# Attention 1: sums of probabilities of four heads in one group of matmuls, with seven buffers of probabilities and a new order of steps

## The chip, the core and the metric

The kernel runs on one core of a Trainium2 chip. Its engines work side by side and meet only at semaphores: TensorE (PE; its weight loads are listed apart as PEld), VectorE (DVE), ScalarE (ACT), GpSimd (POOL) and SyncE (SP), which issues DMAs. The metric is the device time of one execution in microseconds (us), lower being better.

## The reference

The input x has 8 batches of 256 rows of 128 numbers. Four sublayers follow one another, each added to its input and normalized:

```
x = layernorm(x + attention0(x))   # 16 heads of 8, positional encoding, own layernorm inside
x = layernorm(x + moe(x))          # 8 experts, the best 2 by a softmax of the router
x = layernorm(x + attention1(x))   # 16 heads of 64, latent keys and values, rotary, causal
x = layernorm(x + grouped_mlp(x))  # one pair of matrices for each batch
```

The change lies in attention 1. For every head h:

```
scores = q k^T / 8, masked where key > query
probs  = exp(scores) / sum over keys of exp(scores)
out_h  = probs v_h ;  attention1 = concat(out_h) wo^T
```

The kernel computes exp(scores - max) without the division, multiplies it with the latent values, and divides by the row sums later.

## The kernel before

One program is written for each engine. The work of a batch is split into chains: chain 0 (projections of attention 0), 1 (its scores and products), 5 (its output and layer norm), 2 (the experts and the projections of attention 1), 3 (scores, exponentials and products of attention 1), 4 (its normalization, the output product, the last sublayer and the store), and w (constant weights). On each engine the table `ORDER` says, one digit a step, which chain takes its next step. Every engine runs its steps strictly in this order, so a step whose semaphore has not come holds up all steps behind it. Several batches are under way at once.

Attention 1, chain 3, for one batch:

- PE computes the scores of each head once for the maximum (L1132). DVE masks them and takes the maximum (L827).
- PE computes the scores again, transposed, keys on partitions and queries on columns (L1152 to L1154, in two banks of PC used in turn). ACT takes the exponential of 384 columns (L595) into one of four buffers `Pr3[:, h % 4]`. POOL clears what the mask excludes on the diagonal blocks (L465).
- Behind the scores of heads 3, 5, 7 and so on, PE takes a pair of heads p: four products with the latent values (L1166) into columns 0 to 255 of the bank PCo, the two heads on two halves of 64 output partitions; then the sums (L1172) into columns 256 to 383. A sum is a matmul whose stationary side `pairsel` (32 columns) has ones in the column of this pair, so that the sums of all pairs land on different rows and zeros are added elsewhere. A tile of 32 output partitions holds one head of the pair (hh) and one half of the queries (q). The causal mask leaves three blocks of (keys k, queries q): (0,0), (0,1), (1,1). This makes six matmuls a pair: tiles 0 and 64 get one each, tiles 32 and 96 two each.
- ACT copies all 384 columns from PCo to OL (L602); POOL adds the 128 columns of sums to `ssum` (L474, or copies them for the first pair, L476). PE may write PCo again for the next pair only when the copy is done.
- Chain 4: DVE takes the reciprocal of `ssum` (L840), splits it, PE spreads it over the rows (L1187), DVE multiplies (L854), PE applies the output product (L1196).

A matmul on fp32 data is two instructions in the trace: six matmuls stand there as x12, four as x8.

Of the kernel before, what the change touches and what calls it, by code (L numbers as in the profile page):

```python
# [11 lines left out]
ACT = mybir.ActivationFunctionType  # L12
AX = mybir.AxisListType

B, S, D = 8, 256, 128
P = 128
T = S // P
H = 16
# [15 lines left out]
    "pe": "00011111111111111110w01w011111111111111111111ww111w151ww115w11w151ww1151w1151w10011101121112122111221111"  # L34
           "12212211221112151221152121512551101011102122212211111221111121211111111111152112111113352333333225111122"
           "33112233152233520233022310223321133131313213222333322333322133322333113213221112233114311341311413413531"
           "44445133221522343224331225322315221102103133133110313331331333123322233332233311223113221111111121142421"
           "41114221133431313435422342231152233114242132235322352353100313323313223213313323231332323133311232033132"
           "31223311331131221141143113111432111411124121151141353145412115532211332241022014322313123333313033332313"
           "22323332323331232313312123111112124111123341114133114313315122354441412233112233252331223342243122332313"  # L40
           "13133333123223233132323331221333132253151111111331143113133111111113341245242433434334225335352532332343"
           "22423232332233322332333333232223332232222424224243323234434343223222233232323323234234333333323222223332"
           "33333222333333333333333344444334334334333333344333333333333333333334444444444",
    "dve": "w0011111111111111111www0w0111155511511115111111515555555050222222222222222222221115155215112511251511210"
           "21501215152252225222522252111111155253323333223223222521212122122511233123311235532331350255255502225222"
           "22222222222222422424334324343343525252321222241445243323312434524311235132154351114012115215555111205222"
           "22222222224444224422224222323232232223135523454423141213325434244352433315223535120152515122125521221522"
           "12112221102233322422422423224324223223434211551513511541324413124515523132153412334354422105455112105222"
           "22222222224442243434333223223552522452321212222114233423341233423313244425411142211212222122212212112225"
           "54544353335335554335442245552332322222424232325323522343254552555424454524522222222222242224422244224224"  # L50
           "23232223232222223324343242433233323233344422422422222222222233333333444444433333333434444444444444444444"
           "44444",
    "act": "000ww0w0w1011111111111111111ww1ww01w01110111211222111112211221221221222222000221111121111121111211111222"
           "22222222220202231223302133113131231233333233332332333312321122311121111112222242222222202033333033333333"
           "31232333323333121311231111112211122111211222222242222222003332333233333233332333332303332231221111121111"
           "11112112112122222420220222333333033332313233332333312331332113111221112111211111222222222242232233233333"
           "33323233332333323332313211111111111111111122222232332433222323233223332233233333323233323222222222222222"
           "22222432333333323233233323332333233333333334333333333333333333334",
    "pool": "w0wwwww000w0w0005522220022220252252002222202522332332533333333233332332333323300242222202425333323333335"
           "33333333233332332200224222242202533333333332533332333332333323220024202522243323333353333333323333233332"  # L60
           "32022242222334233233333333333233332333233255242335332234323532333233232333333333232222242222223323334333"
           "332333233323332333334333343333333333333333333344",
    "sp": "000000000w00w0000002222222200002222222240000222222224022222002022040002222222242222222242222222242222222"
# [13 lines left out]
def build(nc, a, out):  # L77
    ctx = ExitStack()
    with ctx:
# [77 lines left out]
        Pr3 = sb("Pr3", [P, 4, 384])  # L157
        OL = sb("OL", [P, (H // 2 + 1) * S])
# [26 lines left out]
        ones_row = sb("ones_row", [1, P])  # L185
# [182 lines left out]
        def _(pool):  # L368
# [88 lines left out]
            def chain3():  # L457
                for b in range(B):
                    for h in range(H + 3):
                        if h < H:  # L460

                            yield
                            pool.wait_ge(probs3, upto(b, H, h + 1))
                            diagonal = Pr3[:, h % 4, :].rearrange("p (a n) -> p a n", n=P)[:, 0:3:2, :]
# [832 lines left out]
```

## Time and profile before

| | |
|---|---|
| median of 3 runs | 687.99 us (684.33 to 688.36) |
| the profiled execution, its own time | 688.23 us |
| its span, first to last instruction | 686.3 us |
| PE busy | 600.0 us, 87% |
| DVE, ACT, POOL busy | 484.7, 318.0 and 268.2 us |
| mean granted clock of TensorE | 0.949 of full speed |

The page of the profile shows busy shares, 40 slices of the span, the chain of work that ended last, and the costliest groups of instructions. A PE matmul's duration contains its way through the pipeline: successive matmuls overlap, so what one costs the engine is read from the distance between starts in the timeline, not from its duration.

### The profile page before, as it was taken

The numbers are of one execution on the slowest core, as the hardware profiler recorded it, in microseconds if no ns is written. First come the engines' busy times: TensorE is split into PE (matmuls) and PEld (weight loads), VectorE is DVE, ScalarE is ACT, GpSimd is POOL, SyncE is SP. The second block draws the span as 40 slices with busy tenths as digits, with TensorE's granted clock in tenths as the row PEclk, the third lists the DMA queues.
The fourth block names the chain that finished last, engine by engine and source line by source line (L and its number), as shares of the span: only waits on it lengthen the run. The fifth ranks groups of instructions, "written<-read, shape, count | busy, mean of one in ns | idle before, by whom it ended". The sixth has DMA issues, their size and how long they took to land.

```text
span 686.3 us, 16448 instructions
## 1 busy us (share of the span) xinstructions
PE 600.0 (87%) x6324; PEld 448.5 (65%) x6324; DVE 484.7 (71%) x1494; ACT 318.0 (46%) x666; POOL 268.2 (39%) x437
## 2 busy tenths in 40 slices
PE   2589999889999999999999999999999879966964
PEld 1126677457877876787768776886588658745644
DVE  3542748989678978799869786979774688765222
ACT  1054373723764466545663565456526425630420
POOL 3540123412571366245613561256115533650421
PEclk9999999978999999999999999999999979996975
DMA  4792040580355024700850337005500072172000
GB/s 105 216 401 75 4 104 9 140 233 2 75 152 157 3 63 118 210 10 14 220 149 2 76 100 215 2 9 158 151 2 9 32 218 59 41 217 60 9 1 8
DMA packets 37245, 65.68 MB, mean 96 GB/s; under 512 B 4264, under 2 KB 27984, under 8 KB 35824
## 3 DMA queue, kind: packets, MB, share of 16 engines
q1 hardware_dynamic: 35392, 54.78, 29.4%
q0 software_dynamic: 1776, 9.87, 3.9%
q8 instruction: 50, 0.82, 0.5%
q14 instruction: 27, 0.22, 0.1%
HBM read 44.18 MB, written 20.45 MB: 94 GB/s over the span
## 4 chain that ended last, share of the span: by engine, by line
PE 67%; DVE 15%; issue 7%; ACT 4%; POOL 4%; DMA 3%; SPq 1%; POOLq 0%; DVEq 0%; ACTq 0%
PE PB L1043 9%; PE PCo L1166 7%; PE PB L1086 7%; PE PCo L1196 5%; PE PCo L1172 5%; PE PAo L1001 5%; PE PA L983 4%; DVE PC L827 4%; PE PC L1152 3%; PE PC L1154 3%; PE PC L1153 3%; PE PA L965 3%; PE PC L1132 2%; ACT Pr L531 2%; PE PAo L1013 2%
## 5 line engine op out<-in xcount | busy, mean ns | idle before, releaser
L680 DVE TENSOR_REDUCE mx<-PA 128x2 f32<-128x512 f32 x128 | 84.8, 683 | 35.6 <-PE PA L965 34.3
L827 DVE CUSTOM_DVE_ANT_0 PC<-PC,c_future 128x128 f32<-128x128 f32 (+1 forms) x256 | 84.5, 384 | 20.8 <-PE PC L1132 20.5
L531 ACT ACTIVATE Pr<-PA 128x512 f32<-128x512 f32 x128 | 71.3, 600 | 16.6 <-PE PA L983 16.5
L451 POOL TENSOR_TENSOR ysum<-ysum,y 128x256 f32<-128x256 f32 x56 | 41.2, 735 | 84.1 <-ACT y L562 84.1
L595 ACT ACTIVATE Pr<-PC 128x384 f32<-128x384 f32 x128 | 62.2, 492 | 24.5 <-PE PC L1154 21.7
L1086 PE MATMUL PB<-c_w,hT 128*128 128x128 f32 x512 | 70.8, 282 | 1.0 <-ACT y L562 0.6
L1086 PEld LDWEIGHTS PB<-c_w,hT 128*128 128x128 f32 x512 | 63.8, 196 | 4.5 <-issue 2.0
L562 ACT ACTIVATE y<-PB,cw 128x128 f32<-128x128 f32 x128 | 40.0, 364 | 57.8 <-PE PB L1086 34.5
L1153 PE MATMUL PC<-KQ 128*128 128x256 f16 (+1 forms) x256 | 63.3, 247 | 0.0
L1152 PE MATMUL PC<-KQ 128*128 128x256 f16 (+1 forms) x256 | 61.1, 248 | 1.6 <-issue 1.3
L465 POOL TENSOR_SCALAR_AFFINE_SELECT Pr<-Pr 128x256 f32<-128x256 f32 x128 | 51.9, 413 | 26.6 <-ACT Pr L595 22.3
L965 PE MATMUL PA<-Km,Q 96*128 96x256 f16 x256 | 50.5, 297 | 12.3 <-DMA Q<-q_rows 8.3
L1166 PE MATMUL PCo<-Pr,lat 128*64 128x256 f32 (+1 forms) x512 | 55.7, 338 | 5.1 <-ACT OL L602 2.6
L1154 PE MATMUL PC<-MT,c_i 128*128 128x256 f16 (+1 forms) x256 | 56.9, 248 | 0.0
L553 ACT ACTIVATE hT<-PB 128x512 f32<-128x512 f32 x56 | 33.5, 598 | 50.2 <-PE PB L1043 49.9
L602 ACT COPY OL<-PCo 128x384 f32<-128x384 f32 x64 | 30.6, 478 | 53.1 <-PE PCo L1172 51.2
L983 PE MATMUL PA<-Q,Km 128*128 128x256 f16 x256 | 46.1, 287 | 9.1 <-ACT Pr L531 7.5
L810 DVE TENSOR_TENSOR rot<-PB,c_cos 128x512 f32<-128x512 f32 x56 | 38.3, 684 | 18.5 <-PE PB L1043 18.4
L744 DVE SCALAR_TENSOR_TENSOR hT<-hT,PB 128x512 f32<-128x512 f32 x56 | 38.2, 682 | 15.4 <-ACT hT L553 15.3
L1043 PE MATMUL PB<-x12s,w1s 128*128 128x256 f16 x336 | 48.1, 281 | 1.0 <-DVE hT L744 0.9
L1166 PEld LDWEIGHTS PCo<-Pr,lat 128*64 128x64 f32 x512 | 31.8, 136 | 24.6 <-issue 8.8
L1132 PE MATMUL PC<-KQ 128*128 128x128 f16 (+1 forms) x256 | 39.7, 259 | 4.4 <-DVE mx L827 4.0
(204 smaller groups left out, 1278.2 us busy)
## 6 DMA issues: line engine op xcount, KB each, us to landing
KQ<-q_heads SPq DMA_DIRECT2D x64, 256.0 KB, 5.1
k_heads<-khl SPq DMA_DIRECT2D x16, 512.0 KB, 4.3
q_heads<-qhl SPq DMA_DIRECT2D x16, 512.0 KB, 4.0
KQ<-k_heads SPq DMA_DIRECT2D x16, 512.0 KB, 4.5
Km<-k_rows SPq DMA_DIRECT2D x8, 512.0 KB, 5.0
Km<-k_rows SPq DMA_DIRECT2D x8, 256.0 KB, 5.6
KQ<-in_W POOLq DMA_DIRECT2D x1, 2048.0 KB, 13.2
rot<-in_W2T POOLq DMA_DIRECT2D x1, 2048.0 KB, 16.6
```

Of the source, the lines that this page charges most:

```text
L531: s.activation(Pr[:, h % 8, :], PA[:, h % 2, :], ACT.Exp, scale=SCALE0).then_inc(probs, 1)
L595: s.activation(Pr3[:, h % 4, :], PC[:, h % 2, 0:384], ACT.Exp, scale=SCALE1).then_inc(probs3, 1)
L680: v.reduce_max(mx[:, :, h], PA[:, h % 2, :].rearrange("p (t k) -> p t k", t=T), AX.X).then_inc(smax_read, 1)
L827: i = v.tensor_tensor_reduce(PC[:, h % 2, ks], PC[:, h % 2, ks], c["future"][:, ks], -1.0, 3e38, ALU.add, ALU.min, mx3[:, t, h:h + 1])
L965: i = mm(PA[:, h % 2, t * S:(t + 1) * S], Q4[0:96, b % 2, h // 4, t * P:(t + 1) * P], Km[0:96, b % 2, h // 4, h % 4, :], start=True, stop= ...
L983: i = mm(PA[:, h % 2, k * S:(k + 1) * S], Km[:, b % 2, h // 4, h % 4, k * P:(k + 1) * P], Q4[:, b % 2, h // 4, :], start=True, stop=True)
L1043: i = mm(region, w[:, wp], x[:, xp], start=wp + xp == 0, stop=xp == 1)
L1086: i = mm(PB[:, 1, t * D:(t + 1) * D], hT[:, (e - 1) % 2, f, t * P:(t + 1) * P], c["w2"][:, e - 1, f, :], start=f == 0, stop=f == 1)
L1152: mm(region, KA[:, h, k * P:(k + 1) * P], QH[:, h, q], start=True, stop=False)
L1153: mm(region, KA[:, h, k * P:(k + 1) * P], QL[:, h, q], start=False, stop=False)
L1154: i = mm(region, i16[:, h:h + 1].to_broadcast([P, P]), MT[:, q], start=False, stop=True)
L1166: mm(PCo[64 * hh:64 * hh + 64, k * P:S], lat[:, b % 3, k], Pr3[:, (2 * p + hh) % 4, k * S:k * S + S - k * P], start=k == 0, stop=k == 1, t ...
```

## The change

- The sums of two pairs (four heads) are made together, behind the products of the odd pair: three blocks, and in each block two pairs times two heads, so twelve matmuls where there were two times six.
- For the odd pair the query halves are swapped between the tiles (`(q + pp) % 2`). Each of the four tiles of 32 output partitions then gets three matmuls. Chain 4 reads the reciprocals with the same swap (its table index `n`).
- ACT copies 256 columns of PCo for an even pair and 384 for an odd one. POOL adds sums once for two pairs. DVE's wait for the sums counts 4 a batch instead of 8.
- The probabilities of four heads must outlive the odd pair's step: `Pr3` has seven buffers instead of four. The exponential of head h from 7 on waits for the pair that frees its buffer. To make room, `OL` is shorter and `ones_row`, used once with the constant weights, lies in `ssum`.
- `ORDER` is new on all five engines, with as many steps as before on each except POOL, which has 32 fewer.

```diff
-        Pr3 = sb("Pr3", [P, 4, 384])
-        OL = sb("OL", [P, (H // 2 + 1) * S])
+        Pr3 = sb("Pr3", [P, 7, 384])
+        OL = sb("OL", [P, H // 2 * S + P])
...
-        ones_row = sb("ones_row", [1, P])
+        ones_row = ssum[0:1, :]
...
-                        if h < 3 or h % 2 == 0:
+                        if h < 5 or h % 4 != 1:
                             continue
...
-                        if k:
-                            pool.wait_ge(sums3_added, upto(b, H // 2, k))
+                        if k > 1:
+                            pool.wait_ge(sums3_added, upto(b, H // 4, k // 2))
...
-                            if h >= 4:
-                                act.wait_ge(pv3, upto(b, H // 2, h // 2 - 1))
-                            s.activation(Pr3[:, h % 4, :], PC[:, h % 2, 0:384], ACT.Exp, scale=SCALE1).then_inc(probs3, 1)
+                            if h >= 7:
+
+                                act.wait_ge(pv3, upto(b, H // 2, (h - 7) // 4 * 2 + 2))
+                            s.activation(Pr3[:, h % 7, :], PC[:, h % 2, 0:384], ACT.Exp, scale=SCALE1).then_inc(probs3, 1)
...
-                            if k:
-                                act.wait_ge(sums3_added, upto(b, H // 2, k))
-                            s.copy(OL[:, k * S:(k + 1) * S + P], PCo[:, 0:S + P]).then_inc(pv3_kept, 1)
+                            if k and k % 2 == 0:
+                                act.wait_ge(sums3_added, upto(b, H // 4, k // 2))
+                            n = k % 2 * P
+                            s.copy(OL[:, k * S:(k + 1) * S + n], PCo[:, 0:S + n]).then_inc(pv3_kept, 1)
...
-                            for k, q in ((0, 0), (0, 1), (1, 1)):
-                                for hh in range(2):
-                                    r, o = 32 * (2 * hh + q), (k + q) * P
-                                    i = mm(PCo[r:r + 32, S:S + P], c["pairsel"][:, p], Pr3[:, (2 * p + hh) % 4, o:o + P],
-                                           start=k == 0, stop=k == q, tile_position=(0, r))
+                            if p % 2:
+
+                                for k, q in ((0, 0), (0, 1), (1, 1)):
+                                    for pp in range(2):
+                                        for hh in range(2):
+                                            r, o = 32 * (2 * hh + (q + pp) % 2), (k + q) * P
+                                            i = mm(PCo[r:r + 32, S:S + P], c["pairsel"][:, p - 1 + pp], Pr3[:, (2 * (p - 1 + pp) + hh) % 7, o:o + P],
+                                                   start=q == 0, stop=k == 1, tile_position=(0, r))
                             i.then_inc(pv3, 1)
...
-                                    n, o = (2 * hh + q) * (H // 2) + 2 * k + pp, (T * pp + q) * P
+                                    n, o = (2 * hh + (q + pp) % 2) * (H // 2) + 2 * k + pp, (T * pp + q) * P
```

Where the order moved is seen best in what each engine issues. TensorE at the end of the last batch's attention 1, before (a row is a run of like matmuls; L1166 are products with the latent values, L1172 the sums):

```order
1755 L1152 MATMUL PC<-KQ 128x128
1756 L1153 MATMUL PC<-KQ 128x128
1757 L1154 MATMUL PC<-MT,c_i 128x128
1758 L1166 MATMUL PCo<-Pr,lat 64x256 x2
1759 L1166 MATMUL PCo<-Pr,lat 64x128 x2
1760 L1172 MATMUL PCo<-Pr,c_pairsel 32x128 x6
1761 L1166 MATMUL PCo<-Pr,lat 64x256 x2
1762 L1166 MATMUL PCo<-Pr,lat 64x128 x2
1763 L1172 MATMUL PCo<-Pr,c_pairsel 32x128 x6
```

The same place of the changed kernel, where two lines more make the products L1168 and the sums L1177:

```order
1722 L1154 MATMUL PC<-KQ 128x128
1723 L1155 MATMUL PC<-KQ 128x128
1724 L1156 MATMUL PC<-MT,c_i 128x128
1725 L1168 MATMUL PCo<-Pr,lat 64x256 x2
1726 L1168 MATMUL PCo<-Pr,lat 64x128 x2
1727 L1168 MATMUL PCo<-Pr,lat 64x256 x2
1728 L1168 MATMUL PCo<-Pr,lat 64x128 x2
1729 L1177 MATMUL PCo<-Pr,c_pairsel 32x128 x12
```

The even pair has lost its six sums, and the odd pair has twelve; the number of matmuls is the same.

TensorE where attention 1 of the sixth batch ends and the seventh batch's projections (L1043 with wk and wq) and the eighth batch's router (L1061) stand, before:

```order
1408 L1166 MATMUL PCo<-Pr,lat 64x256 x2
1409 L1166 MATMUL PCo<-Pr,lat 64x128 x2
1410 L1172 MATMUL PCo<-Pr,c_pairsel 32x128 x6
1411 L1043 MATMUL PB<-x12s,wq 128x256 x12
1412 L1166 MATMUL PCo<-Pr,lat 64x256 x2
1413 L1166 MATMUL PCo<-Pr,lat 64x128 x2
1414 L1172 MATMUL PCo<-Pr,c_pairsel 32x128 x6
1415 L1043 MATMUL PB<-x12s,wk 128x256 x12
1416 L1043 MATMUL PB<-x12s,wq 128x256 x12
1417 L1187 MATMUL PCo<-ssplit,c_both 64x128 x8
1418 L928 MATMUL PB<-c_ident,x 128x128 x2
```

The same end in the changed kernel (L1045 are projections and the experts' first product, L930 a transpose, L1063 the router):

```order
1383 L1154 MATMUL PC<-KQ 128x128
1384 L1155 MATMUL PC<-KQ 128x128
1385 L1156 MATMUL PC<-MT,c_i 128x128
1386 L1168 MATMUL PCo<-Pr,lat 64x256 x2
1387 L1168 MATMUL PCo<-Pr,lat 64x128 x2
1388 L930 MATMUL PB<-c_ident,x 128x128 x2
1389 L1063 MATMUL PB<-c_router,x12T 128x8 x2
1390 L1045 MATMUL PB<-x12s,w1s 128x256 x6
1391 L1045 MATMUL PA<-x12s,w1s 128x256 x6
1392 L1168 MATMUL PCo<-Pr,lat 64x256 x2
1393 L1168 MATMUL PCo<-Pr,lat 64x128 x2
1394 L1177 MATMUL PCo<-Pr,c_pairsel 32x128 x12
```

The last two projections have moved up between the scores, and the eighth batch's router and first expert stand ahead of the last pair instead of behind it.

## Rows read from the trace of the kernel before

**Rows 1.** The page: busy time of the engines, 40 slices, the chain that ended last.
```profile
PE 600.0 (87%) x6324; PEld 448.5 (65%) x6324; DVE 484.7 (71%) x1494; ACT 318.0 (46%) x666; POOL 268.2 (39%) x437
...
PEclk9999999978999999999999999999999979996975
...
PE 67%; DVE 15%; issue 7%; ACT 4%; POOL 4%; DMA 3%; SPq 1%; POOLq 0%; DVEq 0%; ACTq 0%
```

**Rows 2.** Busy time by stretch: bounds, PE, PEld, DVE, ACT, POOL, clock, DMA share, GB/s.
```profile
180.00:250.00 70.00, 69.08 (x809) 54.11 (x806) 56.17 (x183) 38.15 (x84) 33.51 (x56) 1.00 0.35 95
250.00:320.00 70.00, 67.94 (x776) 53.03 (x775) 59.12 (x186) 38.94 (x85) 31.34 (x50) 1.00 0.35 96
320.00:395.00 75.00, 72.46 (x826) 56.79 (x825) 61.53 (x199) 42.64 (x89) 34.08 (x57) 1.00 0.39 105
395.00:465.00 70.00, 68.51 (x784) 52.62 (x784) 55.88 (x171) 39.24 (x83) 28.68 (x48) 0.98 0.28 79
465.00:535.00 70.00, 65.48 (x738) 50.23 (x736) 49.47 (x176) 35.72 (x75) 29.76 (x50) 0.98 0.28 78
```

**Rows 3.** Groups of instructions by line, with busy time and mean ns.
```profile
L1172 PE MATMUL PCo<-Pr,c_pairsel 128*32 128x128 f32 x768 | 41.2, 281 | 0.0
...
L602 ACT COPY OL<-PCo 128x384 f32<-128x384 f32 x64 | 30.6, 478 | 53.1 <-PE PCo L1172 51.2 <-POOL ssum L474 1.6
...
L474 POOL TENSOR_TENSOR ssum<-ssum,OL 128x128 f32<-128x128 f32 x56 | 25.5, 456 | 35.3 <-ACT OL L602 35.1
...
L567 ACT COPY x12T<-PB 128x256 f32<-128x256 f32 x8 | 3.1, 386 | 0.0
```

**Rows 4.** Timeline of TensorE, one pair of the last batch: start, us, work.
```profile
642.09 0.64 PE L1172 MATMUL PCo<-Pr,c_pairsel 128*32 128x128 f32 x12
642.66 0.28 PE L1152 MATMUL PC<-KQ 128*128 128x256 f16 x1
```

**Rows 5.** Timeline of TensorE in the constant weights: four tiles, fp32, 128 columns.
```profile
76.78 1.08 PE L919 MATMUL PC<-rot,khl 128*32 128x128 f32 x32
77.79 0.42 PE L922 MATMUL PC<-Pr,ones_row 1*32 1x128 f32 x8
```

**Rows 6.** Timeline of TensorE, 32 matmuls on four tiles, fp16.
```profile
66.92 0.63 PE L1028 MATMUL PAo<-c_i_unit,rsplit 128*32 128x128 f16 x32
67.47 0.38 PE L906 MATMUL PC<-rot,KQ 128*128 128x128 f32 x1
```

**Rows 7.** What TensorE waited for between 535 and 565 us: total, times, longest.
```profile
PE PB L1043 <- DVE rot L814: 4.6, 3, 3.0
PE PB L928 <- DVE rot L815: 2.2, 1, 2.2
```

**Rows 8.** Busy time by stretch, as rows 2, at the lower clock and just before.
```profile
142.10:148.90 6.80, 6.44 (x56) 3.15 (x55) 5.07 (x19) 0.71 (x2) 0.00 (x0) 0.50 0.82 263
551.70:561.90 10.20, 7.87 (x54) 4.80 (x54) 7.48 (x16) 3.41 (x7) 4.24 (x2) 0.50 0.97 266
545.00:551.70 6.70, 2.38 (x26) 1.62 (x19) 6.63 (x12) 1.59 (x3) 3.76 (x3) 1.00 0.29 99
```

**Rows 9.** Timeline of TensorE, pairs of the seventh batch that wait.
```profile
604.28 0.87 PE L1166 MATMUL PCo<-Pr,lat 128*64 128x256 f32 x8 [0.47 <-ACT OL L602]
...
608.00 0.87 PE L1166 MATMUL PCo<-Pr,lat 128*64 128x256 f32 x8 [1.18 <-ACT OL L602]
...
610.88 0.87 PE L1166 MATMUL PCo<-Pr,lat 128*64 128x256 f32 x8 [1.43 <-POOL Pr L465]
```

**Rows 10.** The chain that ended last, the last two pairs: start, us, work.
```profile
656.99 0.60 PE PCo L1172 x12
...
657.61 0.49 ACT OL L602
658.09 0.14 issue
658.23 0.87 PE PCo L1166 x8
```

More of the change, by code:

```diff
@@ L33 @@
 ORDER = {
[L34 to L43, printed above, removed]
@@ L53 @@
[L53 to L58, printed above, removed]
@@ L59 @@
[L59 to L63, printed above, removed]
+    "pe": "000111111111111101101ww0111111111111111111111www111w511w51w511w51151w101w011ww01122221112112111112111112"
+           "11111121112511225121521215151122102101021122121121121112211211121111111111121521125223323233232331225112"
+           "25332323315323321323313313333330131301312322021333113221133212311113232111113111211122111435241243444443"
+           "22133232331333422331422331232351333225113215531133101301233230332231331131212311111321211113211121113311"
+           "12311251231332235333232345225335211020323231223310422324144444311333312412423333213333332132331133122131"
+           "32231131123221111221331112211134223314232141351242113145444332235112323553233140401333313013313133333311"
+           "23222333332233322313221111111211242141123311432331111112233113125112522331153431223132231322123113343314"
+           "21411222455112241141111133333322111133333333322133332113332231133111312235434433242542424224223352234223"
+           "34235533333233222333332233322333332233332222322332332323422323422422324332334334434232332222334422223333"
+           "33333333333333333333333344433434334334343333344333333333333333333334444444444",
@@ new lines @@
+    "act": "000w0w0w0w111111111111111111ww1w00ww02221211111121121111111211221222222220200221111111211211111112112122"
+           "22222222222222232333333333303303232013331121133321131132311111211321122122222242222223333223233303023323"
+           "03313113121311311211311132311113312232232222222020222202223333324233333333323133311321313132313112232211"
+           "11211212211221222222222400333330333333333232333332333231231111112211221112111112122122222222222333332211"
+           "24111111323333311113332333333133323211312211122222222222242223333323323333233332333332333223222322222222"
+           "22222223233334223333332333333233333333333334333333333333333333334",
@@ new lines @@
+    "pool": "0w00wwww00www0005522020222052252222002222222203323353323333533332333233223002422222334323202335333335332"
+           "32332333002322205222522243333433333332333323332323222002224202343335332333335333332333223222022222232333"
+           "42524333335332333333332322224222223333435333323332333352323332222222224333322334333233333233333343333433"
+           "3333333333333344",
+    "sp": "0000000000w00w000002222222200002222222240000222222220000422222222040002222222222242222242222222222222422"
@@ L838, in chain4 @@
                     yield
-                    dve.wait_ge(sums3_added, upto(b, H // 2))
+                    dve.wait_ge(sums3_added, upto(b, H // 4))
                     link(v.reciprocal(ssum[:], ssum[:]))
```

24 lines of the change are left out of this document (12 added, 12 removed).

## The prediction

> **What bounds the kernel now.** I read the page first. TensorE is busy 87% of the span and makes up 67% of the chain that ended last, against 15% for VectorE, 4% for ScalarE and 4% for GpSimd [rows 1]. Then I cut the span into stretches. Between 180 and 535 us, where six batches go through attention 1, TensorE is busy 343.5 of 355 us, the sum of the five rows, and VectorE, the next engine, at most 59.1 of 70 (84%) [rows 2]. So in half of the program hardly anything but TensorE's own work sets the time, and a microsecond taken from it there should come back as a microsecond. Third, the groups by line: the sums are 768 instructions and 41.2 us busy [rows 3], but matmuls overlap, so their price is taken from starts. One pair's sums start at 642.09 and the next scores start at 642.66: 0.57 us a pair [rows 4], 36.5 us for 64 pairs. That is the pot from which the change takes.
>
> **What the sums cost afterwards.** Six matmuls on four tiles of 32 output partitions: two tiles get one matmul, two tiles get two. In fp32 a matmul is two instructions, so the busiest tile has four passes of 128 columns. If the tiles run side by side, the price is four passes and a fixed part. The trace holds a case that is nearly the new form: the constant weights run 32 instructions of the same shape on four tiles, eight a tile, from 76.78 to 77.79, 1.01 us [rows 5]. From 0.57 us for four passes [rows 4] and 1.01 for eight [rows 5], a pass costs 0.11 us and the fixed part is 0.13. The new group of twelve matmuls gives every tile three, six passes: 0.13 + 6 x 0.11 = 0.79 us, where two pairs cost 1.14. **Gain 0.35 us for four heads**; of it 0.22 is two passes fewer, since the idle halves of two rounds are now filled, and 0.13 is the fixed part paid once.
>
> What is that fixed part? Here it is what stands between two kinds of work on a differently divided array. The Trainium skill (TensorEngine Tiling (Array Packing), Key Properties) says that changing the tiling mode, not merely the tile, drains TensorE; by that rule the even pair goes from 64-wide products straight to full-width scores and saves the second of three switches. The rows agree as far as they show a constant beside the passes.
>
> Bounds for this term. From above: both fixed parts gone, 0.48 us. From below: the step from products to scores costs a fixed part of its own that I have not counted, so only 0.22 us is gained. I take 0.35, because the products already carry such a step at their end, towards the sums, within their own time. With 32 groups: 11.2 us, between 7.0 and 15.4.
>
> **What of it is on the path.** Not all. At the end of the sixth batch's attention 1, TensorE waits three times for VectorE's rotary products, 4.6 us in all, and 2.2 us once more [rows 7]: shorter sums there only lengthen the wait. In the seventh batch TensorE waits 0.47, 1.18 and 1.43 us at three pairs, for ScalarE's copy and GpSimd's masking [rows 9]. I drop one group in each place, 2 x 0.35. **30 groups, 10.5 us.** The last batch's pairs stand on the chain one after another [rows 10] and count fully.
>
> **ScalarE.** 32 of 64 copies shrink from 384 columns, 478 ns, to 256, for which the same copy elsewhere takes 386 ns [rows 3]: 2.9 us off an engine busy 46%. Hidden under TensorE, except where the copy itself is the link: the last even pair's copy, 0.49 us, stands between sums and products [rows 10]. Gain 0.1 us.
>
> **GpSimd.** 32 additions fewer at 456 ns [rows 3], 14.6 us off an engine busy 39% [rows 1]. Between 594 and 611 us the masking stands behind additions and the split of keys and queries, and TensorE waits for it or for the copy behind it [rows 9]. There three or four additions fall away, 1.4 to 1.8 us. I count nothing, as it is the same wait from which I dropped a group; it could give 1 us.
>
> **Buffers and waits.** Four heads' probabilities now live until the odd pair's step, behind the scores of head 4m + 5. The exponential of head 7 waits for pair 1, that of head 11 for pair 3. In TensorE's own order pair 1 stands ahead of the scores of head 6, so it is done before the scores of head 7 exist: the new wait ends before the one that it stands beside. Behind ScalarE's waiting step lie its copies and other chains' exponentials, and none is held. What hides this wait is the fixed place of the pair's step; if it came later, TensorE would lack scores to work on. The odd pair's sums last 0.79 instead of 0.57 us and its copy comes 0.2 us later, which the next pair's products see only behind two heads' scores. The smaller store of OL, the shared row of ones and the swapped table index: nothing, they add no instruction.
>
> **VectorE.** Unchanged work. Its 59.1 us of 70 would become 59.1 of 68.6 [rows 2], 86%: it does not become the bound.
>
> **The new order.** Each engine has the same steps as before, bar GpSimd's 32, and the batches overlap as before; the rows of the order differ in detail. One place promises something. Before, TensorE was busy 2.38 of 6.7 us from 545.0 and was then granted the lower of its two levels, 1.2 GHz (0.50), for 10.2 us [rows 8]; the changed order puts both late projections between scores and the eighth batch's router and first experts ahead of the last pair. If all of that hole closed it would give 6.8 us of waits [rows 7] and half of the 7.87 us of work at the lower clock, 3.9 [rows 8], so 10.7 us at most. The same can be lost elsewhere, since 355 us with 11.5 us of idle time [rows 2] leave little to improve and much to spoil. I set it at nothing and let the range carry it.
>
> **Sum.** The profiled execution took 688.23 us, 0.24 above the median of 687.99, so the two can be used alike. 688.2 - 10.5 - 0.1 = **677.6 us**.
>
> **Rivals.**
>
> *The new order gives part back.* TensorE's steps wait somewhere that they did not. For: the order is new throughout and holds every engine to it; a single missed meeting like that at 545 us costs up to 3.0 us [rows 7]. Against: overlap and length are the same, and the shorter work leaves every other engine more slack. Price 4 to 8 us: 682 to 686. Chance 0.18.
>
> *Sums are priced by the instruction, not by the pass.* Twelve instructions in 0.57 us are 0.048 us each; 24 would cost 1.14 again, nothing is gained, and the time is about 688. The Trainium skill (TensorEngine Tiling (Array Packing), Instruction Overhead) gives each matmul an overhead of some 60 cycles and advises against dividing what is already small; by it nothing is gained, as the number of matmuls stays. As an estimate from that page, 24 x 25 ns would be 0.6 us before and after. Against: 32 fp16 instructions on four tiles took 0.55 us (66.92 to 67.47), 0.017 each [rows 6], and 32 of this very shape took 1.01, 0.032 each [rows 5]; both are below 0.048. Chance 0.04.
>
> *The gain is hidden behind other engines.* Only the stretch of rows 2 pays, with attention 1 of five batches and little more, and the tail waits on transfers and GpSimd: 20 groups x 0.35 = 7 us, or with the lower bound 5 us: 681 to 683. For: the waits of rows 7 and 9. Against: the last batch's eight pairs are all on the chain. Chance 0.08, and it borders on the forecast.
>
> *Slower: the lower clock.* Place: from 535 us on, where batches run out and TensorE already ran at half clock after a stretch of little work [rows 8]. Work at the lower level takes twice as long, so half of what is done there is lost. A stretch like that at 142 us, 6.44 us of work [rows 8], costs 3.2 us. To cancel the gain and be 1% slower takes 17 to 18 us, so some five more such stretches: 695 or more. For: TensorE has less work and the same waits. Against: in the full stretches the clock is 0.98 to 1.00 [rows 2], and 1 to 2% less work does not change that. Chance 0.05.
>
> **Chances.** Forecast 0.65 (671 to 681). A change under 1%, 6.9 us, is about what a measurement of this kernel cannot tell from none. Within it lie the first three rivals, 0.30: 681.1 to 694.9. Of the forecast's own cases a few end just above 681; of the hidden-gain cases a few end below; I let these cancel. Faster by over 1%: 0.65. Same: 0.29. Slower: 0.06. The range reaches down to 670, the full gain with most of the hole at 545 us closed, and up to 685, into the order's giving back; beyond it I leave about 0.06 below and 0.13 above.
>
> **What would show it.** The start of the twelve sums and the start of what follows 0.79 us apart; 0.9 or more would mean a fixed part that I missed, 1.14 the price by instruction. The even pair's products followed by scores after 0.80 us as now. Copies of an even pair near 386 ns. TensorE busy some 10 us less, with its idle time near the present 86 us: if busy time falls and idle time rises by as much, the order or another engine has taken the gain. The lower clock in no more slices than before. The forecast is wrong if the waits between 180 and 535 us grow past the present 11.5 us by more than a few.

## The result, and where the time went

The changed kernel takes 667.88 us, the median of 4 runs (665.80 to 669.54), against 688.17 us for the kernel before (684.33 to 689.00, 4 runs): a ratio of 0.973 with a 95% interval of 0.967 to 0.979. It is 20.3 us faster by the medians, and between 14 and 23 us by the interval, where the prediction had 10.6; it lies 2.1 us below the range. The profiled execution took 669.50 us. A ratio, here and below, leaves out runs in a kernel's slower state, more than 1.5% above its fastest run (two of the new sums in the old order, three of those with tiny fillers), while a median has all runs, so the quotient of two medians can differ from the ratio by up to 0.5%.

First the span and the granted clock of both kernels, before and then after:

```profile
core 0: 686.3 us, clock 0.949
```

```profile
core 0: 667.7 us, clock 0.968
```

The page of the changed kernel, the lines that answer to [rows 1]:

```profile
PE 579.9 (87%) x6324; PEld 438.4 (66%) x6324; DVE 486.1 (73%) x1494; ACT 314.6 (47%) x666; POOL 255.2 (38%) x405
...
PEclk9999999789999999989999999999998999997997
...
PE 66%; DVE 20%; ACT 6%; issue 3%; DMA 3%; SPq 1%; POOL 1%; POOLq 0%; DVEq 0%; ACTq 0%
```

TensorE is busy 20.1 us less, with the same 6324 matmul instructions; its idle time, span less busy, went from 86.3 to 87.8 us. GpSimd has 32 instructions and 13.0 us less. But 20.1 us less busy time is not 20.1 us less work: the clock rose too, and work at the lower of the two levels (1.2 instead of 2.4 GHz) takes nearly twice as long: in the trace of before the matmuls of the output product (L1196) start every 112 ns at the upper level and every 213 ns at the lower. So I list the stretches at which the granted clock was 0.50 and take their sum, ten stretches before and seven after (columns of the sum as in rows 2: time, then the busy time of each engine):

```profile
sum 69.60, PE 49.09 PEld 36.11 DVE 35.14 ACT 10.26 POOL 8.21; mean PE 4.91 PEld 3.61 DVE 3.51 ACT 1.03 POOL 0.82
```

```profile
sum 42.90, PE 30.82 PEld 23.50 DVE 26.54 ACT 6.28 POOL 2.54; mean PE 4.40 PEld 3.36 DVE 3.79 ACT 0.90 POOL 0.36
```

TensorE worked 49.1 us at half clock before and 30.8 us after. Half of each, 24.6 and 15.4 us, is by estimate what the lower clock cost. Now every span can be split in three: TensorE's idle time, the lower clock's cost, and what is left, **the work at full clock**.

| span | = work | + idle | + lower clock |
|---|---|---|---|
| before 686.3 | 575.4 | 86.3 | 24.6 |
| after 667.7 | 564.5 | 87.8 | 15.4 |
| difference -18.6 | -10.9 | +1.5 | -9.2 |

The prediction had the first difference (11.2 us for 32 groups) and none of the last.

Each row is one execution, so the differences carry some noise. Worked out in the same way, the work at full clock is 562.6 to 567.1 us in the nine kernels of this document that have the new sums as changed, and 574.0 to 576.8 in the four that have the old ones: the saving is near 10 us, good to some 2. The lower clock varies too. In the later sets the kernel before had a median clock of 0.954 and not the 0.949 of its profiled execution, which is about 7 us less time at the lower level and some 2 us less cost; so perhaps 2 of the 9.2 us belong to that execution and not to the change.

Where the lower clock went is seen at 545 us, the place of [rows 8]. The same 20 us before and after:

```profile
540.00:560.00 20.00, 13.06 (x118) 8.66 (x118) 17.39 (x31) 6.96 (x12) 10.18 (x8) 0.79 0.49 135
```

```profile
540.00:560.00 20.00, 17.93 (x200) 14.00 (x198) 16.82 (x65) 11.13 (x25) 10.87 (x16) 1.00 0.85 237
```

TensorE ran 118 matmul instructions there before and 200 now, and the clock stays at the upper level. The waits of [rows 7] for VectorE's rotary products, 4.6 and 2.2 us, are gone; the longest single wait between 535 and 565 us is now this (line waited for: total, times, longest):

```profile
PE PB L1063 <- ACT x12T L542: 0.5, 1, 0.5
```

It continues later: between 600 and 640 us the kernel before has TensorE busy for 26.38 us at a clock of 0.79, the changed one for 31.31 us at 0.87.

```profile
600.00:640.00 40.00, 26.38 (x243) 19.06 (x241) 22.85 (x89) 8.60 (x18) 12.77 (x20) 0.79 0.44 123
```

```profile
600.00:640.00 40.00, 31.31 (x354) 22.85 (x351) 19.03 (x87) 11.03 (x25) 9.11 (x23) 0.87 0.18 52
```

The full stretch of [rows 2], on the other hand, became worse. The five rows of before add up to 343.5 us of 355; after:

```profile
180.00:535.00 355.00, 335.05 (x3833) 261.32 (x3833) 290.64 (x919) 191.26 (x411) 143.51 (x224) 0.99 0.33 91
```

The idle time there rose from 11.5 to 20.0 us, in many small waits of which these are the largest:

```profile
PE PC L1134 <- DVE mx L829: 3.2, 7, 1.4
PE PB L1045 <- DVE hT L746: 3.2, 6, 1.1
PE PCo L1192 <- DVE OL L856: 2.4, 4, 0.9
```

The sums themselves, in TensorE's timeline (start, us, work), against [rows 4]:

```profile
629.18 0.86 PE L1177 MATMUL PCo<-Pr,c_pairsel 128*32 128x128 f32 x24
629.98 0.28 PE L1154 MATMUL PC<-KQ 128*128 128x256 f16 x1
```

Twelve matmuls (24 instructions) take 0.80 us from start to start; 0.79 was forecast. This holds throughout: 28 of the 32 groups take 0.792 to 0.795 us, and before 57 of the 64 pairs took 0.574 to 0.578 (the others are mostly followed by a wait or by other work).

### The profile page after: what moved, and what is told of

The parts are those of the page before. It is cut to its first block, busy times and chain, and to the rows that moved or that the text cites. A ratio compares the mean times of both kernels' runs of the same rounds, so it can differ in the third digit from the quotient of the medians.

```text
span 667.7 us, 16328 instructions
## 1 busy us (share of the span) xinstructions
PE 579.9 (87%) x6324; PEld 438.4 (66%) x6324; DVE 486.1 (73%) x1494; ACT 314.6 (47%) x666; POOL 255.2 (38%) x405
## 4 chain that ended last, share of the span: by engine, by line
PE 66%; DVE 20%; ACT 6%; issue 3%; DMA 3%; SPq 1%; POOL 1%; POOLq 0%; DVEq 0%; ACTq 0%
PE PB L1045 10%; PE PCo L1168 7%; PE PB L1088 6%; DVE PC L829 5%; PE PCo L1201 5%; PE PAo L1003 5%; PE PA L985 4%; PE PC L1154 4%; PE PA L967 3%; PE PCo L1177 3%; PE PC L1156 3%; PE PC L1155 3%; PE PAo L1039 2%; DVE hT L746 2%; PE PAo L1015 2%
## 5 line engine op out<-in xcount | busy, mean ns | idle before, releaser
L829 DVE CUSTOM_DVE_ANT_0 PC<-PC,c_future 128x128 f32<-128x128 f32 (+1 forms) x256 | 84.1, 387 | 13.7 <-PE PC L1134 13.5
L967 PE MATMUL PA<-Km,Q 96*128 96x256 f16 x256 | 48.7, 292 | 13.2 <-DMA Q<-q_rows 8.2
L1168 PE MATMUL PCo<-Pr,lat 128*64 128x256 f32 (+1 forms) x512 | 55.7, 338 | 2.9 <-ACT OL L604 1.9
L1045 PE MATMUL PB<-x12s,w1s 128*128 128x256 f16 x336 | 47.8, 280 | 7.3 <-DVE hT L746 6.4
L985 PE MATMUL PA<-Q,Km 128*128 128x256 f16 x256 | 44.6, 285 | 8.4 <-ACT Q L525 4.0
L604 ACT COPY OL<-PCo 128x256 f32<-128x256 f32 x64 | 27.3, 427 | 44.6 <-PE PCo L1177 29.5
L1168 PEld LDWEIGHTS PCo<-Pr,lat 128*64 128x64 f32 x512 | 31.7, 136 | 22.0 <-issue 6.3
L421 POOL TENSOR_TENSOR khl<-rot,khl 128x1024 f16<-128x1024 f32 x16 | 34.2, 2138 | 27.3 <-ACT khl L582 27.3
## 6 DMA issues: line engine op xcount, KB each, us to landing
rot<-in_W2T POOLq DMA_DIRECT2D x1, 2048.0 KB, 13.8
```

Of the source, the lines that this page charges most:

```text
L829: i = v.tensor_tensor_reduce(PC[:, h % 2, ks], PC[:, h % 2, ks], c["future"][:, ks], -1.0, 3e38, ALU.add, ALU.min, mx3[:, t, h:h + 1])
L967: i = mm(PA[:, h % 2, t * S:(t + 1) * S], Q4[0:96, b % 2, h // 4, t * P:(t + 1) * P], Km[0:96, b % 2, h // 4, h % 4, :], start=True, stop= ...
L985: i = mm(PA[:, h % 2, k * S:(k + 1) * S], Km[:, b % 2, h // 4, h % 4, k * P:(k + 1) * P], Q4[:, b % 2, h // 4, :], start=True, stop=True)
L1045: i = mm(region, w[:, wp], x[:, xp], start=wp + xp == 0, stop=xp == 1)
L1168: i = mm(PCo[64 * hh:64 * hh + 64, k * P:S], lat[:, b % 3, k], Pr3[:, (2 * p + hh) % 7, k * S:k * S + S - k * P], start=k == 0, stop=k == ...
```

## The experiments

Every kernel was timed beside the kernel before, whose medians in the later sets were 686.07, 686.12 and 686.47 us, 2 us below that of the first set; so up to 2 us between medians of different sets can be the set. All kernels are gathered here first; idle and lower clock are worked out from each one's profiled execution as above, which is not always near its median (that of the new order to 490 us took 691.00 us, and that of the old order to 480 us 667.55). Fillers are explained further down; in their rows TensorE counts as idle while it works on fillers alone.

| kernel | median us (range, runs) | ratio to before | idle | lower clock |
|---|---|---|---|---|
| new sums, old order | 683.14 (676.99-688.22, 10) | 0.993 [0.989, 0.998] | 89.4 | 29.2 |
| old sums, new order | 690.16 (687.72-696.11, 10) | 1.006 [1.003, 1.010] | 95.0 | 15.0 |
| no swap of halves | 675.11 (674.73-676.84, 4) | 0.983 [0.979, 0.987] | 86.1 | 15.5 |
| old order to 535 us, then new | 676.80 (674.97-679.01, 4) | 0.985 [0.981, 0.989] | 86.5 | 20.8 |
| new sums, old order, filled | 671.49 (667.28-673.57, 4) | 0.978 [0.973, 0.982] | 89.9 | 11.5 |
| new sums, new order, filled | 662.62 (662.00-663.33, 5) | 0.965 [0.963, 0.968] | 87.5 | 7.8 |
| old order to 480 us, then new | 664.57 (663.27-667.55, 4) | 0.969 [0.965, 0.972] | 80.0 | 19.6 |
| new order to 490 us, then old | 684.57 (682.91-691.09, 10) | 0.999 [0.996, 1.002] | 100.3 | 26.1 |
| old to 480, then new, filled | 662.73 (658.83-664.95, 6) | 0.967 [0.963, 0.971] | 79.7 | 12.9 |
| before, filled | 678.29 (674.96-679.14, 4) | 0.989 [0.985, 0.994] | 87.2 | 13.0 |
| old order, tiny fillers | 684.13 (675.30-687.88, 10) | 0.992 [0.987, 0.996] | 88.6 | 31.7 |
| before with seven buffers | 687.67 (682.14-689.94, 10) | 1.002 [0.998, 1.005] | 85.5 | 27.1 |

**The two halves of the change, each alone.** The changed kernel with the order table of before (GpSimd's without the steps that fell away):

```diff
 ORDER = {
-    "pe": "000111111111111101101ww0111111111111111111111www111w511w51w511w51151w101w011ww01122221112112111112111112"
+    "pe": "00011111111111111110w01w011111111111111111111ww111w151ww115w11w151ww1151w1151w10011101121112122111221111"
...
```

> The changed kernel's sums, copies, additions and seven buffers, with the order of the kernel before on all engines (GpSimd's less its 16 x 2 dropped additions). Theory A: the shorter sums give 11 us of TensorE's time, of which 10 to 11 arrive, and the new order gives the other 9 to 10: about 677.5 us, 0.985 of before. Theory B: the shorter sums, copies and additions also close the hole at 545 us by themselves, and the order matters little: 668 to 671 us. Theory C: the new order gives everything and the sums are hidden: 686 to 688 us.

And the kernel before with the changed one's table, GpSimd's with the additions of the even pairs put back:

```diff
 ORDER = {
-    "pe": "00011111111111111110w01w011111111111111111111ww111w151ww115w11w151ww1151w1151w10011101121112122111221111"
+    "pe": "000111111111111101101ww0111111111111111111111www111w511w51w511w51151w101w011ww01122221112112111112111112"
...
```

> The kernel before with the changed kernel's order (GpSimd's with the four further additions of each batch put in ahead of the masking of heads 4, 8 and 12 and at the end). Theory A: 677 to 680 us, and the two parts add up to the whole. Theory B: 686 to 690 us. Theory C: about 668 us. If both this one and the one with the old order stand at 685 or more, the two parts need each other, since each order was made for its own durations.

Measured: 683.14 and 690.16 us. No theory of the first expectation held this; nearest is the last sentence of the second. The new sums alone give 3 us by the medians (1 to 8 by the interval), the new order alone costs 4, together they give 20 (18 against the later medians of before). Neither part carries the gain by itself. The clocks of the two profiled executions:

```profile
core 0: 683.2 us, clock 0.943
```

```profile
core 0: 685.8 us, clock 0.966
```

For the new sums in the old order, at 540 us and behind it:

```profile
540.00:551.20 11.20, 4.07 (x56) 2.88 (x56) 11.06 (x20) 2.60 (x4) 6.17 (x4) 1.00 0.55 165
551.20:558.00 6.80, 6.62 (x46) 4.28 (x47) 3.60 (x9) 2.97 (x6) 2.12 (x1) 0.50 0.94 271
...
sum 77.20, PE 58.47 PEld 40.28 DVE 34.41 ACT 12.77 POOL 10.26; mean PE 4.87 PEld 3.36 DVE 2.87 ACT 1.06 POOL 0.85
```

The hole is as it was, its wait for VectorE's rotary products too:

```profile
PE PB L1045 <- DVE rot L816: 5.0, 3, 3.0
PE PB L930 <- DVE rot L817: 3.1, 1, 3.1
```

Against before, the span changes by -3.1 us: work -10.8, idle +3.1, lower clock +4.6. The saving is there, 683.2 - 89.4 - 29.2 = 564.6 us of work as in the changed kernel, but TensorE meets the same waits sooner and works more at half clock. This is one execution of each, but the clocks of all runs go the same way: a median of 0.948 against 0.954 for the kernel before in the same set. The ten runs spread widely, and with the clock: the three at 677 to 678 us had a mean clock of 0.953 to 0.958, the four above 685 us one of 0.941 to 0.943.

For the old sums in the new order the sum at the lower clock is

```profile
sum 46.40, PE 30.02 PEld 20.90 DVE 25.57 ACT 6.40 POOL 2.44; mean PE 5.00 PEld 3.48 DVE 4.26 ACT 1.07 POOL 0.41
```

so the order by itself does take 9.6 us from the lower clock's cost (24.6 to 15.0), and gives back 8.7 in idle time (86.3 to 95.0). That profiled execution, at 687.72 us and a clock of 0.966, was the quickest of the ten; the others had 0.949 to 0.961, so for them the gain of clock was smaller. Between 180 and 535 us alone it idles 26.8 us, against 11.5 before and 20.0 in the changed kernel. Two things are not separated here: GpSimd's 32 further additions stand at places that the changed kernel's order does not fix, and that order comes with seven buffers and ran here with four. Between the changed kernel and the first of these two, which has the same sums, nothing but the order differs: 1.6 us of idle time and 13.8 us of lower clock (29.2 to 15.4). That is what the new order is worth to the new sums.

**No swap of halves.** The twelve matmuls stay together, but the odd pair keeps its halves, so two tiles get four matmuls and two get two: eight passes on the busiest tile instead of six.

```diff
-    r, o = 32 * (2 * hh + (q + pp) % 2), (k + q) * P
+    r, o = 32 * (2 * hh + q), (k + q) * P
...
-    start=q == 0, stop=k == 1, tile_position=(0, r))
+    start=k == 0 and pp == 0, stop=k == q and pp == 1, tile_position=(0, r))
...
-    n, o = (2 * hh + (q + pp) % 2) * (H // 2) + 2 * k + pp, (T * pp + q) * P
+    n, o = (2 * hh + q) * (H // 2) + 2 * k + pp, (T * pp + q) * P
```

> The changed kernel without the swap of query halves for the odd pair: twelve sums in one group, but tiles 0 and 64 get two matmuls and tiles 32 and 96 four, so eight passes instead of six. If a group costs 0.13 us and 0.11 a pass, a group takes 1.01 us instead of 0.79 and the kernel 32 x 0.22 = 7 us more: 675 us. If the gain comes from grouping alone (one step between array layouts fewer, by the instruction), a group stays at 0.79 and the time at 668. If the order depends on the exact length of the sums, more than 7 us is lost.

Measured 675.11 us, 7.2 more than the changed kernel, and in the timeline

```profile
532.57 1.09 PE L1177 MATMUL PCo<-Pr,c_pairsel 128*32 128x128 f32 x24
533.60 0.28 PE L1154 MATMUL PC<-KQ 128*128 128x256 f16 x1
```

1.03 us for the same 24 instructions (1.024 to 1.027 in 29 of 32 groups). 32 x (1.03 - 0.80) = 7.4 us. So with the count of instructions held, a pass of the busiest tile costs 0.115 us; and since the step from four passes in 12 instructions (0.577) to six in 24 (0.795) costs 0.109 a pass, the doubled count adds nothing that these rows show. The 0.36 us of gain a group split as forecast: 0.23 from the swap and 0.13 (2 x 0.577 - 1.027) from paying the fixed part once. What that fixed part is, a switch between differently divided arrays or something else, no run tests.

**From where on the order matters.** Three tables joined from the old and the new: the old one up to about 535 us, the rest from the new; the same with the joint at about 480 us; and the reverse, new up to 490 us and then old. All have the new sums. TensorE's table with the joint at 480 us, in part:

```diff
 ORDER = {
-    "pe": "000111111111111101101ww0111111111111111111111www111w511w51w511w51151w101w011ww01122221112112111112111112"
...
-           "21411222455112241141111133333322111133333333322133332113332231133111312235434433242542424224223352234223"
+    "pe": "00011111111111111110w01w011111111111111111111ww111w151ww115w11w151ww1151w1151w10011101121112122111221111"
...
+           "13133333123223233132323331221333132253151111111111111211332231133111312235434433242542424224223352234223"
            "34235533333233222333332233322333332233332222322332332323422323422422324332334334434232332222334422223333"
```

> The changed kernel whose steps follow the order of before up to what had started by 535 us in the trace of before, and from there the changed order of what is left. Theory A in its narrow form: the gain of the new order lies in its last fifth, where the hole at 545 us closes and less time is spent at the lower clock (24.6 us lost to it before, 15.4 after), while its middle has more idle time than the old one (about 19 against 11.5 us between 180 and 535 us). Then this is at or under the changed kernel: 662 to 668 us. If the gain of the order is spread over the program: 673 to 677 us.

> The changed kernel in the old order up to what had started by 480 us, then the changed order of what is left. With the switch at about 535 us it took 676.8: the hole at 520 to 550 us was still there (9 us of idle time, 4.6 us lost to the clock) as its cause lies before the switch. If the hole is what the new order mends, the switch at 480 us lets it be mended: 667 to 671 us. If the gain of the order is spread over the program: 675 to 678 us.

> The changed kernel in the changed order up to what had started by 490 us in its trace, then the old order of what is left. If the hole from 540 us on and the tail make the difference: 678 to 684 us. If the gain of the order lies before 490 us: 667 to 671 us.

Measured 676.80, 664.57 and 684.57 us; the second lies below what either theory had. With the joint at 535 us the hole stays (from 534.9 to 548.6 us TensorE is busy 9.32 of 13.7 us, at 0.50), and 9 us of the gain are missing. With the joint at 480 us the median is 3.3 us below that of the changed kernel, but the kernel before was 2 us faster in that set too, and the intervals of the two ratios overlap (0.965 to 0.972 and 0.967 to 0.979). With the old order behind 490 us all of the gain is gone: a ratio of 0.999, and 100.3 us of idle time in a profiled execution that is 6 us above the median. So what the new order gives, it gives behind 480 us, where the last batches meet, while the part before it has more idle time than the old one:

```profile
180.00:535.00 355.00, 340.35 (x3922) 264.85 (x3921) 288.34 (x920) 193.41 (x415) 147.56 (x233) 0.98 0.33 91
```

With the old order up to 480 us TensorE idles 14.7 us here, with the new one 20.0.

**Does the clock follow TensorE's own activity?** If the lower clock behind a hole comes from the idleness of TensorE, matmuls that nobody reads, placed in the hole, should keep it up. Such steps were put into TensorE's order where it waits, from 537 us on with the old order (124 matmuls of 512 columns) and from 546 us with the new one (78). They write the bank PAo, which nothing reads any more once the last batch's attention 0 is done; their wait is for that:

```diff
+            def fillers():
+                for n in [3, 4, 12, 12, 1, 1, 4, 4, 9, 2, 10, 3, 3, 3, 3, 7, 1, 1, 2, 2, 12, 3, 3, 3, 3, 12, 1]:
+                    yield
+                    pe.wait_ge(res1_added, B)
+                    for _ in range(n):
+                        mm(PAo[:], i16[:], w1s[:, 0].rearrange("p e n -> p (e n)")[:, 0:512], start=True, stop=True)
...
-            in_order(ORDER["pe"], chainw=weights(), chain0=chain0(),
+            in_order(ORDER["pe"], chainf=fillers(), chainw=weights(), chain0=chain0(),
```

> The new sums with the old order, as the first experiment, and 124 matmuls of 512 fp16 columns that nobody reads, put into TensorE's waits from 537 us on, each group a little shorter than the wait that it stands in (25 of them in the hole at 537 to 551 us). The output stays the same. Theory D: what the sums gained was given back to the clock; 17.7 us were lost to work at the lower level after 537 us in the first experiment's trace, and the extra matmuls keep TensorE busy through the waits, so most of it returns: 667 to 672 us, against 683. Theory E: the clock is not what matters, the waits are; the extra matmuls then cost nothing or a little: 683 to 687 us.

> The changed kernel with 78 such matmuls in TensorE's waits from 546 us on. Theory D: 6.0 us are lost to work at the lower level after 540 us in its trace; most of it returns: 662 to 665 us. Theory E: 668 to 671 us.

Measured 671.49 us, 11.7 less than the same kernel without the fillers, and 662.62 us, 5.3 less than the changed kernel (all its runs lie below all of the changed kernel's, which were taken in another set, with the kernel before 2 us slower). Filled old order:

```profile
core 0: 668.0 us, clock 0.980
```

```profile
540.00:551.20 11.20, 9.86 (x70) 5.57 (x70) 10.50 (x19) 3.68 (x5) 5.12 (x4) 1.00 0.71 206
551.20:558.00 6.80, 6.26 (x65) 5.16 (x65) 5.65 (x34) 1.41 (x3) 1.44 (x1) 1.00 0.86 264
...
sum 26.20, PE 23.00 PEld 16.92 DVE 17.12 ACT 4.12 POOL 1.59; mean PE 3.83 PEld 2.82 DVE 2.85 ACT 0.69 POOL 0.26
```

The second row is the one that stood at 0.50 without fillers. The cost of the lower clock fell from 29.2 to 11.5 us. The filled new order is the fastest kernel of the study; its page and its sum at the lower clock:

```profile
PEclk9999999799999999989999999999997999999998
```

```profile
sum 21.70, PE 15.63 PEld 11.20 DVE 15.84 ACT 4.79 POOL 2.04; mean PE 3.91 PEld 2.80 DVE 3.96 ACT 1.20 POOL 0.51
```

**The rival: it is the issuing, not the activity.** The added steps could help by holding TensorE's queue, or by the shift that they bring. The same 124 matmuls in the same places, of 8 columns:

```diff
-    mm(PAo[:], i16[:], w1s[:, 0].rearrange("p e n -> p (e n)")[:, 0:512], start=True, stop=True)
+    mm(PAo[:, 0:8], i16[:], w1s[:, 0].rearrange("p e n -> p (e n)")[:, 0:8], start=True, stop=True)
```

> The new sums in the old order with the same 124 matmuls in the same places, but of 8 columns instead of 512. Theory D: they keep TensorE hardly busier than before, the clock falls as without them, and the time stays at 680 to 685 us. If it is the mere presence of instructions or a shift of the steps behind them that helped, it is about 671 us as with 512 columns.

Measured 684.13 us, as without any (683.14), with a sum at the lower clock of

```profile
sum 80.80, PE 63.48 PEld 45.31 DVE 37.61 ACT 13.10 POOL 9.30; mean PE 4.88 PEld 3.49 DVE 2.89 ACT 1.01 POOL 0.72
```

So it is TensorE's activity, and not the added steps. Nor do the fillers shorten the waits: with them counted as idle, idle time is 89.9 us against 89.4 without them in the old order, and 87.5 against 87.8 in the new one. All that the profiled executions gain is lower clock. The Trainium skill (TensorE: Matmul & The Clock Gate, What's actually happening) says that a monitor gates TensorE's clock by how busy it has lately been, and that activity lifts the gate; by that rule unread work in a hole pays, and the pair of filled kernels agrees, 671.49 us with long fillers against 684.13 with tiny ones. The same page of the Trainium skill (TensorE: Matmul & The Clock Gate, Terms) prices the loss at the whole throttled time times one minus the ratio, half of the time here. By that, the five unfilled kernels that have the same instructions, the new sums in five orders, would have 551.8 to 559.1 us of work at full clock; with half of TensorE's *busy* time they have 562.7 to 566.1, a spread half as wide, so the tables here count busy time.

**The kernel before, filled, and the joined order, filled.** The fillers as above, 115 of them in the kernel before (from 542 us) and 76 in the kernel with the joint at 480 us (from 543 us):

```diff
+                for n in [5, 12, 10, 1, 1, 5, 6, 2, 1, 1, 10, 3, 3, 3, 3, 6, 1, 1, 2, 2, 12, 3, 3, 3, 3, 12, 1]:
...
+                for n in [1, 1, 1, 2, 2, 6, 2, 2, 1, 7, 3, 3, 1, 1, 2, 2, 2, 12, 3, 3, 3, 3, 12, 1]:
```

> The kernel before, sums and order untouched, with 115 unread matmuls in TensorE's waits from 542 us on. Theory D: 14.8 us are lost to the lower level after 540 us in its trace, and most of it returns: 672 to 677 us. With both kernels in the old order filled, the sums should then be worth what they are worth in TensorE's work less the waits that grow, 5 to 11 us, and no longer the 3 us that were seen without the filling. Theory E (waits, not the clock): 686 to 690.

> The kernel with the switch of order at 480 us, which took 664.6, with 76 unread matmuls in TensorE's waits from 543 us on. 6.8 us are lost to the lower level after 540 us in its trace. If the two gains add: 658 to 661 us.

Measured 678.29 us: the kernel before gains 8 us by fillers alone, and its time is 1.3 us above the expected range. With fillers in both, the new sums in the old order are worth 678.29 - 671.49 = 6.8 us (8 by the two ratios) instead of 3, nearer to the 10.9 us of work that they save; and the new order is worth another 8.9 (671.49 - 662.62). The profiled executions of these two are 6.7 us apart: 3.7 of lower clock (11.5 to 7.8), 2.4 of idle time (89.9 to 87.5) and 0.6 of work, which is within its noise.

The joined order, filled, gave 662.73 us, no better than the filled new order, and its median is above what I had expected: its lower-clock stretches at 140, 150, 157, 410, 475 and 495 us lie before the first filler and remain, so that the cost of the lower clock is 12.9 us against 7.8.

**Seven buffers alone.** The kernel before with `Pr3` of seven buffers, the smaller `OL`, the shared row of ones, and nothing else:

```diff
-        Pr3 = sb("Pr3", [P, 4, 384])
+        Pr3 = sb("Pr3", [P, 7, 384])
...
-                            if h >= 4:
-                                act.wait_ge(pv3, upto(b, H // 2, h // 2 - 1))
+                            if h >= 7:
+                                act.wait_ge(pv3, upto(b, H // 2, (h - 7) // 2 + 1))
```

> The kernel before with seven buffers of probabilities instead of four and nothing else. The pair's products stand ahead of the scores that would need its buffers, so no wait of ScalarE goes away: 685 to 688 us, no difference. If the buffers had held ScalarE back: 680 us or less.

Measured 687.67 us, a ratio of 1.002 [0.998, 1.005]: nothing, as the prediction had it.

## Why the prediction was right or wrong

- **The price of the sums: right.** 0.79 us forecast for the group of twelve, 0.80 measured; 0.11 us a pass forecast, 0.115 from the run without the swap. The rival by the instruction (a time near 688 us) is excluded: 24 instructions take 0.80 us in one pattern and 1.03 in another, and never the 1.14 that it asked for. TensorE's work at full clock fell by 10.9 us, good to some 2, where 11.2 were forecast for 32 groups.
- **The even pair's products are followed by scores after 0.80 us,** as forecast; no new fixed part there.
- **Buffers, GpSimd, ScalarE: right, and small.** The buffers give nothing alone. GpSimd lost 32 instructions and 13.0 us (14.6 forecast), ScalarE 3.4 us (2.9 forecast), both off the path for the most part.
- **"I set it at nothing and let the range carry it", the new order: wrong, and this is the step that failed.** I had named the hole at 545 us and priced it at up to 10.7 us. It closed. With the order put back, the same sums take 683.14 us instead of 667.88: the term that I set at nothing measured 15 us (14 by the two ratios), more than the 10.7 that I had called the most, and by the profiled executions 13.8 us of it are lower clock and 1.6 idle time. The trace before had carried part of the price (waits of 6.8 us with 7.87 us of work at 0.50 behind them), and the changed order of steps at that very place was readable; that nothing was the likeliest value I took from not knowing where the rest would go, and that was no reason. A term with a named place, a price and a visible edit that aims at it should enter the sum at a share of its price. And I priced only one hole, while the stretch between 600 and 640 us, with a clock of 0.79 before and 0.87 after, was a second one. Which of the closed places gives how much no run separates.
- **"30 groups on the path, 10.5 us": the saving is right, the assumption under it was not.** I took the sums' gain to arrive whatever the order. In the old order 3 us of it arrived, and by the profiled executions 3.1 us of idle time and 4.6 of lower clock took the rest. With TensorE's waits filled, 7 to 8 us arrived. The hidden-gain rival named the waits, but not the clock (and its lower bound should read 20 x 0.22 = 4.4 us instead of 5, which changes nothing here).
- **The rival "slower: the lower clock" had the mechanism and the wrong sign for this change.** The new sums in front of the old order's waits came with more half-clock time (24.6 to 29.2 us of cost, and a median clock of 0.948 against 0.954). The new order more than reversed it.
- **The rival "the new order gives part back" was half right.** Between 180 and 535 us idle time rose by 8.5 us, far past the "few" that I had set as the sign of a miss; it was outweighed by what came behind it. The joint at 480 us, with 14.7 us of idle time there, suggests that some of it can be had back, but its time is not clearly lower.
- **The chance of faster, 0.65, was on the right side, in part by luck; the range ended 2.1 us too high.** With the order worth nothing, as the sum had it, the time is 683.14 us and the ratio 0.993, a change under 1%; it was the order, which the sum left out, that carried the change past 1%. The range would have held the time if its lower end had been the sum of the full 11.2 us and the full 10.7 us, 666 us, which are both numbers of the text.

What stays open: why short stretches between 115 and 163 us and around 500 us sit at the lower clock in nearly every kernel, and others in some of them only (near 285 and near 415 us), since no fillers were put before 535 us; why runs of one kernel differ in clock (below); and which of the many moves in the new order behind 480 us does most, as only joints at 480, 490 and 535 us were tried.

## What to carry to other kernels

Split a span into work at full clock, idle time of TensorE and half of its busy time at the lower level, before and after: busy time alone mixes a saving with a change of the clock. Shortening work inside a fixed order can lose most of its worth to waits and clock until the order is made anew for it (here 3 us alone, -4 for the order alone, 20 together), so the two should be forecast and measured as one. Where a long wait of TensorE can't be closed, unread matmuls in it are worth trying: they took the kernel before from 686 to 678 us and the changed one from 667.9 to 662.6 (in another set, where the kernel before was 2 us faster too).

## What was not expected of the hardware

One program shows a spread of clock and time from run to run that goes together: the kernel before ran in 681.5 us at a mean clock of 0.964 and in 690.1 at 0.944, the new sums in the old order in 677.0 at 0.958 and in 688.2 at 0.941. So 8.6 us go with 0.020 of clock in the one, and 11.2 us with 0.017 in the other. The filled new order, with the least time at the lower level, stayed between 662.0 and 663.3 us; but a small share of it is no warrant, as the old sums in the new order spread over 8.4 us.
